# The order of a two-layer gated block's steps, written out by hand in place of a rule for the first attention

### What does this kernel compute?

```python
def _L0_xattn_ref(q, k, v, ...):            # 16 heads of width 8
    attn = softmax(einsum('bhnc,bhmc->bhnm', qh, kh) / sqrt(c_per_head))
    out = einsum('bhnm,bhmc->bhnc', attn, vh)
    return out.reshape(b, n, h * ch) @ Wo + bo

def _L0_ffn_ref(x, ...):
    logits = silu(x @ rw1 + rb1) @ rw2 + rb2      # router, then top 2 and softmax
    for e in range(8):
        out = out + we[:, None] * (silu(xf @ w1[e] + b1[e]) @ w2[e] + b2[e])

x = x + tanh(g_xattn[0]) * _L0_xattn_ref(_layernorm(x), ctx, ctx, ...)
x = x + tanh(g_ffn[0])   * _L0_ffn_ref(_layernorm(x), ...)
x = x + tanh(g_xattn[1]) * _L1_xattn_ref(_layernorm(x), ctx, ctx, fside, ...)   # one head, side term
x = x + tanh(g_ffn[1])   * _L1_ffn_ref(_layernorm(x), ...)                      # gelu experts
```

### What was edited?

The list of the first attention, made by the rule above, is written out, and the list of the experts and of the second attention, which was written out already, has many steps at other places. No step is added or taken away. In the first attention `weigh` comes one to two pairs behind its `s2` (two around a change of units), two to four score blocks of the unit after next stand between `split_max` and the next `s2`, and `put_max` stands behind some of them. Before the units, `values` of the first layer comes ahead of the first score blocks. At the end of the attention the router's `router_tanh` comes one `s2` later, and the router's `down` stands behind the second-to-last value product instead of ahead of it. In the experts and the second attention mainly `halve`, `down`, `bias2`, `turn_we`, `norm` and `root` are moved by up to a few steps.

```diff
-LEAD, AHEAD = 2, 5
-def maxima_at():
...
-def attention0(splits):
-    for n in range(UNITS * PAIRS):
-        i, p = divmod(n, PAIRS)
-        if p == PAIRS - 1 and i < UNITS - 1:
-            steps.append(("put_max", i + 1))
-        steps.append(("s2", i, p))
...
-        steps += FIRST_TILE.get((i, p), [])
...
-        steps += others.get(n, [])
-        if n:
-            steps.append(("weigh",) + divmod(n - 1, PAIRS))
-        if p == 0 and i:
-            steps.append(("keep_out", i - 1))
...
+    s1 = lambda i, c, *heads: [("s1", i, h, c) for h in heads]
     return steps + [
-        ("silu_table",), ("down", 0, -1, 0), ("weigh", 7, 5), ("weigh", 7, 6), ("keep_out", 7), ("tanh", 0), ("pick", 0, 0),
...
+        ("values", 0, 2), *s1(0, 0, 0, 2, 1), ("values", 0, 3), *s1(0, 0, 3), *s1(0, 1, 0, 2), ("keys1", 0), *s1(0, 1, 1, 3),
...
+        ("s2", 2, 4), ("weigh", 2, 2), ("s1_rest", 3, 0),
+        ("s2", 2, 5), ("s1_rest", 3, 1), ("split_max", 3), ("weigh", 2, 3), *s1(4, 0, 0), ("values", 1, 3), *s1(4, 0, 2, 1),
+            ("put_max", 3), ("weigh", 2, 4),
+        ("s2", 2, 6), *s1(4, 0, 3), ("split", 4),
+        ("s2", 3, 0), *s1(4, 1, 0), ("weigh", 2, 5), *s1(4, 1, 2), ("weigh", 2, 6), ("keep_out", 2), *s1(4, 1, 1),
+        ("s2", 3, 1), *s1(4, 1, 3),
+        ("s2", 3, 2), ("weigh", 3, 0), *s1(4, 2, 0),
+        ("s2", 3, 3), *s1(4, 2, 2), ("weigh", 3, 1), *s1(4, 2, 1), ("split", 5), *s1(4, 2, 3),
...
+        ("s2", 6, 5), ("s1_rest", 7, 1), ("weigh", 6, 3), ("split_max", 7), ("finish", "m0", (0,)), ("weigh", 6, 4), ("put_max", 7),
+        ("s2", 6, 6), ("turn", "m0", (0,)), ("split", 11), ("weigh", 6, 5),
+        ("s2", 7, 0), ("weigh", 6, 6), ("router", 0), ("keep_out", 6),
+        ("s2", 7, 1), ("weigh", 7, 0),
+        ("s2", 7, 2), ("router_tanh", 0), ("silu", 0), ("weigh", 7, 1),
+        ("s2", 7, 3),
+        ("s2", 7, 4), ("weigh", 7, 2), ("weigh", 7, 3),
+        ("s2", 7, 5),
+        ("s2", 7, 6), ("weigh", 7, 4), ("weigh", 7, 5), ("down", 0, -1, 0), ("weigh", 7, 6), ("silu_table",), ("keep_out", 7),
+            ("tanh", 0), ("pick", 0, 0),
+        *up(0, 0, 0), ("turn_out", 3), ("halve", 0, 0, 0),
...
```

More of the change, by code:

```diff
@@ L62, in pair_tiles @@
     return range(2 * p, min(2 * p + 2, KT))
-LEAD, AHEAD = 2, 5
[L67 to L73, removed]
-def maxima_at():
[L78 to L91, removed]
-def attention0(splits):
-    steps, others = [], maxima_at()
-    for n in range(UNITS * PAIRS):
-        i, p = divmod(n, PAIRS)
-        if p == PAIRS - 1 and i < UNITS - 1:
-            steps.append(("put_max", i + 1))
-        steps.append(("s2", i, p))
[L102 to L107, removed]
-        steps += FIRST_TILE.get((i, p), [])
-        if i == UNITS - 2 and p < QT:
-            steps.append(("scale_side", p))
-        steps += splits[n * len(splits) // (PAIRS * (UNITS - 1)):(n + 1) * len(splits) // (PAIRS * (UNITS - 1))]
-        steps += others.get(n, [])
-        if n:
-            steps.append(("weigh",) + divmod(n - 1, PAIRS))
-        if p == 0 and i:
-            steps.append(("keep_out", i - 1))
-    return steps
 def program():
     both, parts = tuple(range(QT)), range(len(CHUNKS))
-    splits = [("split", n) for n in range(len(SPLITS))]
     steps = [("warm", 24, 0), ("norm", "q", both), ("root", "q", both), ("finish", "q", both), ("turn", "q", both), ("keys0", 0), ("query0",)]
@@ L143, in program @@
-        *up(0, 6, 0), ("finish", "m0", (1,)), ("down", 0, 2, 0), ("turn", "m0", (1,)), ("halve", 0, 5, 0), ("down", 0, 3, 0),
-        *up(0, 7, 0), ("bias2", 0, 0), ("halve", 0, 6, 0),
-        *up(0, -1, 1), ("down", 0, 4, 0),
[L146 to L157, removed]
[3 rows of a table removed]
@@ L161, in program @@
[L161 to L166, removed]
-            ("root", "m1", (1,)), ("finish", "m1", (1,)),
@@ L168, in program @@
[L168 to L179, removed]
+        ("values", 0, 2), *s1(0, 0, 0, 2, 1), ("values", 0, 3), *s1(0, 0, 3), *s1(0, 1, 0, 2), ("keys1", 0), *s1(0, 1, 1, 3),
+            *s1(0, 2, 0), ("keys1", 1), *s1(0, 2, 2, 1), ("keys1", 2), *s1(0, 2, 3),
@@ new lines, in program @@
+        ("s1_rest", 0, 0), ("s1_rest", 0, 1), ("split_max", 0), ("keys1", 3), *s1(1, 0, 0, 2, 1), ("values", 1, 0), ("put_max", 0),
+            *s1(1, 0, 3), *s1(1, 1, 0), ("values", 1, 1),
+        ("s2", 0, 0), *s1(1, 1, 2, 1),
+        ("s2", 0, 1), *s1(1, 1, 3), *s1(1, 2, 0), ("weigh", 0, 0),
+        ("s2", 0, 2), *s1(1, 2, 2), ("weigh", 0, 1),
+        ("s2", 0, 3), *s1(1, 2, 1, 3), ("s1_rest", 1, 0), ("weigh", 0, 2),
+        ("s2", 0, 4), ("split", 0), ("s1_rest", 1, 1), ("weigh", 0, 3),
@@ new lines, in program @@
+        ("s2", 0, 5), ("split_max", 1), *s1(2, 0, 0, 2), ("put_max", 1), ("weigh", 0, 4),
+        ("s2", 0, 6), *s1(2, 0, 1, 3),
+        ("s2", 1, 0), ("weigh", 0, 5), *s1(2, 1, 0, 2), ("weigh", 0, 6), ("keep_out", 0),
+        ("s2", 1, 1), *s1(2, 1, 1), ("split", 1),
+        ("s2", 1, 2), *s1(2, 1, 3), ("weigh", 1, 0), *s1(2, 2, 0),
+        ("s2", 1, 3), *s1(2, 2, 2), ("weigh", 1, 1), ("values", 1, 2), *s1(2, 2, 1, 3),
+        ("s2", 1, 4), ("weigh", 1, 2),
+        ("s2", 1, 5), ("s1_rest", 2, 0), ("s1_rest", 2, 1), ("split_max", 2), ("weigh", 1, 3), ("split", 2), *s1(3, 0, 0, 2),
+            ("put_max", 2), ("weigh", 1, 4),
@@ new lines, in program @@
+        ("s2", 1, 6), *s1(3, 0, 1, 3),
+        ("s2", 2, 0), ("weigh", 1, 5), *s1(3, 1, 0, 2), ("weigh", 1, 6), ("keep_out", 1), *s1(3, 1, 1),
+        ("s2", 2, 1), *s1(3, 1, 3),
+        ("s2", 2, 2), ("weigh", 2, 0), *s1(3, 2, 0), ("turn_out", 0), ("split", 3),
+        ("s2", 2, 3), *s1(3, 2, 2), ("weigh", 2, 1), *s1(3, 2, 1, 3),
+        ("s2", 2, 4), ("weigh", 2, 2), ("s1_rest", 3, 0),
+        ("s2", 2, 5), ("s1_rest", 3, 1), ("split_max", 3), ("weigh", 2, 3), *s1(4, 0, 0), ("values", 1, 3), *s1(4, 0, 2, 1),
+            ("put_max", 3), ("weigh", 2, 4),
@@ new lines, in program @@
+        ("s2", 2, 6), *s1(4, 0, 3), ("split", 4),
[3 more added lines that the diff above has]
+        ("s2", 3, 3), *s1(4, 2, 2), ("weigh", 3, 1), *s1(4, 2, 1), ("split", 5), *s1(4, 2, 3),
+        ("s2", 3, 4), ("weigh", 3, 2), ("s1_rest", 4, 0),
+        ("s2", 3, 5), ("s1_rest", 4, 1), ("split_max", 4), ("weigh", 3, 3), *s1(5, 0, 0, 2), ("put_max", 4), ("weigh", 3, 4),
@@ new lines, in program @@
+        ("s2", 3, 6), *s1(5, 0, 1, 3),
+        ("s2", 4, 0), ("weigh", 3, 5), ("split", 6), *s1(5, 1, 0, 2), ("weigh", 3, 6), ("keep_out", 3),
+        ("s2", 4, 1), *s1(5, 1, 1, 3), ("weigh", 4, 0),
+        ("s2", 4, 2), ("split", 7), ("turn_out", 1), *s1(5, 2, 0),
+        ("s2", 4, 3), *s1(5, 2, 2), ("weigh", 4, 1), ("turn_attn", 0), *s1(5, 2, 1),
+        ("s2", 4, 4), *s1(5, 2, 3), ("project", 0), ("weigh", 4, 2), ("weigh", 4, 3), ("s1_rest", 5, 0),
+        ("s2", 4, 5), ("s1_rest", 5, 1), ("split_max", 5), *s1(6, 0, 0, 2), ("put_max", 5), ("split", 8),
@@ new lines, in program @@
+        ("s2", 4, 6), *s1(6, 0, 1, 3), ("weigh", 4, 4),
+        ("s2", 5, 0), ("weigh", 4, 5), ("norm", "m0", (0,)), *s1(6, 1, 0, 2), ("weigh", 4, 6), ("keep_out", 4),
+        ("s2", 5, 1), *s1(6, 1, 1, 3),
+        ("s2", 5, 2), ("weigh", 5, 0), *s1(6, 2, 0),
+        ("s2", 5, 3), *s1(6, 2, 2), ("weigh", 5, 1), *s1(6, 2, 1, 3),
+        ("s2", 5, 4), ("weigh", 5, 2), ("root", "m0", (0,)),
+        ("s2", 5, 5), ("s1_rest", 6, 0), ("s1_rest", 6, 1), ("split_max", 6), ("weigh", 5, 3), *s1(7, 0, 0), ("scale_side", 0),
+            *s1(7, 0, 2), ("put_max", 6), ("weigh", 5, 4),
@@ new lines, in program @@
+        ("s2", 5, 6), ("split", 9), *s1(7, 0, 1, 3),
+        ("s2", 6, 0), ("weigh", 5, 5), *s1(7, 1, 0, 2), ("weigh", 5, 6), ("keep_out", 5),
+        ("s2", 6, 1), *s1(7, 1, 1), ("weigh", 6, 0), *s1(7, 1, 3), ("turn_out", 2),
+        ("s2", 6, 2), *s1(7, 2, 0),
+        ("s2", 6, 3), *s1(7, 2, 2), ("weigh", 6, 1), *s1(7, 2, 1, 3),
+        ("s2", 6, 4), ("weigh", 6, 2), ("s1_rest", 7, 0), ("scale_side", 1), ("split", 10),
+        ("s2", 6, 5), ("s1_rest", 7, 1), ("weigh", 6, 3), ("split_max", 7), ("finish", "m0", (0,)), ("weigh", 6, 4), ("put_max", 7),
@@ new lines, in program @@
+        *up(0, 0, 0), ("turn_out", 3), ("halve", 0, 0, 0),
+        *up(0, 1, 0), ("turn_we", 0, 0), ("turn_attn", 1), ("halve", 0, 1, 0),
+        *up(0, 2, 0),
+        *up(0, 3, 0), ("down", 0, 0, 0), ("project", 1), ("norm", "m0", (1,)), ("halve", 0, 2, 0), ("halve", 0, 3, 0),
+        *up(0, 4, 0), ("down", 0, 1, 0), ("root", "m0", (1,)), ("bias2", 0, 0), ("finish", "m0", (1,)),
+        *up(0, 5, 0), ("halve", 0, 4, 0),
+        *up(0, 6, 0), ("down", 0, 2, 0), ("turn", "m0", (1,)),
+        *up(0, 7, 0), ("halve", 0, 5, 0), ("down", 0, 3, 0), ("halve", 0, 6, 0), ("halve", 0, 7, 0),
@@ new lines, in program @@
+        *up(0, -1, 1), ("down", 0, 4, 0),
+        *up(0, 0, 1), ("down", 0, 5, 0), ("halve", 0, -1, 1),
+        *up(0, 1, 1), ("down", 0, 6, 0), ("halve", 0, 0, 1), ("down", 0, 7, 0),
```

(29 more changed lines are left out.)

### What did one profiled run look like?

One profiled execution on the slowest core, in us unless ns is written; L12 is line 12 of the kernel. 1 busy time (PEld: TensorE's weight loads), 2 busy tenths in 40 slices (PEclk: granted clock), 3 DMA queues, 4 the chain that ended last, 5 costly groups with the idle time before them and its releaser, 6 DMA issues.

```text
span 174.7 us, 5527 instructions; the slowest of 8 cores (171.5 to 174.7 us)
## 1 busy us (share of the span) xinstructions
PE 158.2 (91%) x2240; PEld 109.2 (63%) x2240; DVE 142.4 (82%) x351; ACT 115.2 (66%) x250; POOL 118.8 (68%) x110
## 2 busy tenths in 40 slices
PE   7687999999999999899997499996999979979994
PEld 5354364555454545354553389896769749979993
DVE  1579998996989999999839868877788588889694
ACT  3163349887787877698889558587558039865950
POOL 2439209999999999999999836556531244666860
PEclk9999999999999999999999858999999999999999
DMA  5946689996315351440000000000000000000000
GB/s 112 199 132 137 152 309 358 306 302 254 112 76 188 121 178 25 164 124 0 6 0 4 0 4 0 4 0 4 2 0 4 0 2 4 0 4 0 4 19 15
DMA packets 4968, 14.50 MB, mean 83 GB/s; under 512 B 1056, under 2 KB 2160, under 8 KB 4912
## 3 DMA queue, kind: packets, MB, share of 16 engines
q1 hardware_dynamic: 4192, 13.09, 24.3%
q0 software_dynamic: 464, 0.87, 2.0%
q10 hardware_dynamic: 288, 0.20, 0.6%
HBM read 12.40 MB, written 0.13 MB: 72 GB/s over the span
## 4 chain that ended last, share of the span: by engine, by line
PE 58%; DVE 19%; POOL 8%; issue 7%; ACT 4%; DMA 3%; POOLq 0%; DVEq 0%; ACTq 0%
PE pO L769 14%; PE pB L755 8%; PE pA L724 8%; PE pA L817 7%; PE pB L799 7%; DVE mxp L988 4%; DVE probs L1040 4%; POOL probs L523 3%; PE pB L688 2%; DVE rz L1051 2%; POOL rst L467 2%; DMA first<-in_first 2%; ACT probs L592 2%; POOL eg L527 2%; PE pO L860 2%
## 5 line engine op out<-in xcount | busy, mean ns | idle before, releaser
L988 DVE TENSOR_REDUCE mxp<-pA 128x1 f32<-128x512 f32 x96 | 59.7, 684 | 3.4 <-PE pA L724 2.4
L592 ACT ACTIVATE probs<-pB 128x1024 f32<-128x1024 f32 (+1 forms) x56 | 53.6, 963 | 11.5 <-PE pB L755 11.0
L605 ACT ACTIVATE staging<-pB,rest 128x128 f32<-128x128 f32 x132 | 36.8, 378 | 15.3 <-PE pB L799 15.0
L523 POOL TENSOR_SCALAR probs<-staging 128x512 f16<-128x512 f32 x33 | 24.3, 740 | 21.4 <-ACT staging L605 19.0
L769 PE MATMUL pO<-probs,vst 128*9 128x128 f32 (+1 forms) x832 | 33.0, 274 | 1.0 <-ACT probs L592 0.7
L1040 DVE SCALAR_TENSOR_TENSOR probs<-staging,probs 128x512 f16<-128x512 f32 x33 | 24.6, 755 | 3.2 <-POOL probs L523 3.1
L817 PE MATMUL pA<-w2hi,probs 128*128 128x128 f16 (+1 forms) x264 | 26.0, 218 | 0.2 <-DVE probs L1040 0.2
L769 PEld LDWEIGHTS pO<-probs,vst 128*9 128x9 f32 (+1 forms) x832 | 17.2, 90 | 13.5 <-issue 5.4
L799 PE MATMUL pB<-y16hi,w1hi 128*128 128x128 f16 x132 | 25.6, 230 | 0.0
L799 PE MATMUL pB<-y16hi,w1lo 128*128 128x128 f16 x132 | 25.6, 229 | 0.0
L799 PE MATMUL pB<-y16lo,w1hi 128*128 128x128 f16 x132 | 25.6, 229 | 0.0
(11 more groups left out here) (170 smaller groups left out, 260.4 us busy)
## 6 DMA issues: line engine op xcount, KB each, us to landing
staging<-in_w_split SPq DMA_DIRECT2D x9, 768.0 KB, 8.0
sc<-in_side SPq DMA_DIRECT2D x2, 800.5 KB, 14.8
ctxT<-in_ctxT SPq DMA_DIRECT2D x3, 256.0 KB, 5.7
kst<-khi SPq DMA_DIRECT2D x6, 100.1 KB, 6.4
staging<-in_w_split SPq DMA_DIRECT2D x1, 528.0 KB, 6.2
staging<-in_w_split SPq DMA_DIRECT2D x1, 516.0 KB, 3.6
staging<-in_w_split SPq DMA_DIRECT2D x1, 512.0 KB, 3.6
rest<-in_rest POOLq DMA_DIRECT2D x1, 429.5 KB, 5.0
```

Of the source, the lines that this page charges most:

```text
L523: pool.tensor_scalar(hid16[k][0], hid[k], HID_SCALE[l], 0.0, ALU.mult, ALU.add).then_inc(hid_hi, 1)
L592: act.activation(halves[0], halves[1], ACT.Exp, scale=SIDE_SCALE ** 2 * HD ** -0.5).then_inc(b_done, 1)
L605: last = act.activation(hid[(n - 1) % HIDS][:, cols], bank[:, cols], ACT.Silu if l == 0 else ACT.Gelu, scale=UNSCALE, bias=rb1[:, c:c + 1] ...
L988: v.reduce_max(mxp[i % 2][:, h, c:c + 1], bank[:, 0:CHUNKS[c][1]], axis=AX.X).then_inc(a_done, 1)
```

### How fast was the old version?

| | |
|---|---|
| median of 3 runs | 176.49 us |
| the profiled execution's own time | 176.56 us |
| its span, slowest core (others from 171.5) | 174.7 us |
| TensorE busy | 158.2 us (91%) |
| VectorE busy | 142.4 us (82%) |
| ScalarE busy | 115.2 us (66%) |
| GpSimd busy | 118.8 us (68%) |
| maxima of the score blocks, VectorE, x96 | 59.7 us |
| exponentials of the pairs, ScalarE, x56 | 53.6 us |
| value products, TensorE, x832 | 33.0 us |

### What was expected?

In the first attention ScalarE, TensorE and VectorE were taken to run near full, VectorE nearest. From 176.5 us, 1.4 (attention) and 0.9 (router) come off, nothing for the experts: 174.2 us, range 172.0 to 177.0.

### What happened to the run time?

New time over old: 0.9873, so faster.

The kernel after takes 174.28 us (median of 4 runs, 173.99 to 175.09) against 176.44 us for the kernel before (176.17 to 177.5): a ratio of 0.9873, with a 95% interval of 0.9831 to 0.9915. The profiled execution spans 172.7 us on its slowest core.

What follows compares the result with a forecast made beforehand.

Steps and rivals of the forecast that it cites:

- VectorE kept fed in the attention: First attention: later value products and score blocks made ahead keep VectorE fed, about 60% of its 2.4 us waits, 1.4 us.
- The router's wait: End of first attention: earlier silu ahead of GpSimd's split and one more value product shorten TensorE's 2.19 us wait, 0.9 us.
- The strongest way to no gain: End of attention: later tanh puts silu beside the split, GpSimd holds back first halving, value products pile up; 177.0 us.
- The experts, counted as nothing: Reordered experts and second attention: no gain counted, with 1 us either way.

### Why the total was right and its three terms were wrong

**The forecast time, 174.2 us against 174.28 measured, was right by luck; its account was not.** It counted 1.4 us in the attention, 0.9 us at the router and nothing in the experts. The errors cancelled. The main cause of the measured gain is the reordered list of the experts and of the second attention: with that part alone exchanged the kernel took 173.74 us (ratio 0.9837, 0.9786 to 0.9888), with the attention's part alone 176.9 us (ratio 1.0039, 1.001 to 1.0068).

**VectorE kept fed in the attention: the mechanism was right, its place on the path was wrong.** The forecast was that 1.4 us of VectorE's waits would come off the path, and the last maximum of the scores ended 1.64 us earlier (85.82 to 84.18 us, median of the cores). The step that failed is that these waits lay on the path to the end. The second expert, the first one behind the attention's last steps, started only 0.23 us earlier (100.16 to 99.93), and two kernels with the old attention list started it at 99.59 and 99.57 us. Between the last maximum and the second expert stand a normalization, the router, its silu and the split of its result, and VectorE runs them beside GpSimd's weight splits, whose last pass ends at 98.96 us before and 98.64 us after, as the work on GpSimd is the same (68.1 us busy of the 70 from 26 to 96 us in both). The silu ends 0.55 us behind the GpSimd pass in which it starts, and 4.60 to 4.61 us ahead of the end of the last split, on each of the eight cores in both traces. I took the silu's 3.28 us on the slowest core as something that an earlier start would mend; its median over the cores rose from 2.28 to 2.94 us. The last link of the chain is a 128x1 subtraction behind the router, which ends 0.01 to 0.02 us behind GpSimd's last pass on every core of both kernels, and on which the second expert has to wait.

Shortening GpSimd's last three passes (which leaves out the low parts of some weights) showed that the gain is swallowed at this place: the kernel then took 169.69 us with the new attention list and 170.97 with the old one, and the second expert started at 96.28 and 97.53 us. So the attention's list is worth about 1.3 us there, and nothing in the kernel as it is. How much of this is the shorter pass, the earlier end of the row or the clock, these two runs don't tell apart.

**The router's wait, 0.9 us, was wrong.** The low half was ready 0.33 us earlier (96.98 to 96.65), and TensorE waited 2.08 us for it on the slowest core instead of 2.19. The forecast hoped for a silu ahead of the split. It started only 0.58 us earlier (91.68 to 91.10 us, medians), as the new list puts the tanh one exponential later, and 0.7 us inside the split's pass on every core. With the tanh put one exponential earlier that came true, and the silu took 0.69 us; but the next pass took 3.21 us beside the same split and the 128x1 subtraction 2.09 us beside the next. The low half was ready 1.34 us earlier and the second expert came only 0.22 us earlier, and the kernel took 173.94 us. The strongest way to no gain that the prediction named, the silu wholly beside the split and 177.0 us, did happen: with the attention's part alone the kernel took 176.9 us. In the whole change it was paid for by the experts.

The Trainium skill, SBUF — State Buffer, section Who interferes with whom, says that VectorE and GpSimd share one pair of ports, that a VectorE instruction with two SBUF inputs contends with a GpSimd instruction that reads SBUF, that this is an exclusive lock in which the order of issue decides who blocks, and that on trn2 `tensor_reduce` never contends. The traces agree: the silu takes 2.94 us when it starts 0.72 us after GpSimd's pass and 0.69 us when it starts 0.19 us ahead of it, while the 82 reductions beside the splits take 0.677 to 0.693 us each.

**The experts, counted as nothing with 1 us either way, were the term that was wrong most.** Alone they gave 2.9 us from the second expert to the end (73.31 to 70.43 us, medians of the cores). TensorE takes the rows of the next tile in the order of the list, and in the kernel before the step on GpSimd that normalizes them stood behind two halvings of hidden rows: TensorE stood still for 1.2 us there, on cores at full clock, and not at all with the new list. Moving that one step past two halvings in the kernel before gave 175.53 us (ratio 0.9944), the new list of the first tile's eight experts 175.02 us (ratio 0.992). The rest lies mostly in the second tile: up to the first layer's last expert sum the new list gives 2.4 us, of which the first tile's part alone gives 1.2, and 0.5 us come behind it. A second wait of the same kind, for the rows of the second attention, goes from 1.56 to 0.54 us with the whole new list and stays at 1.56 in the two kernels just named. That fits 1.0 of the remaining 1.2 us, but it wasn't tried by itself. The prediction had read no waits of that part, though they stood in the trace.

**Clock.** The two halves' gains don't add: 174.28 us with both against 173.74 with the experts' alone, within each other's intervals. In the kernel after TensorE is less busy between 84 and 100 us (10.47 us on the slowest core, against 12.77; medians 11.55 and 13.08), since it now finishes earlier and waits as long for the router. After that, six of eight cores ran at 1.2 GHz for 6.8 us and two for 3.4 us; before, two did for 6.8 us, three for 3.4 us, and three didn't. The eighth expert then starts 11.05 us after the first, against 9.83 us with the old attention. The other runs go the same way: with the new attention list and unchanged splits all eight cores showed such a stretch in three kernels out of three (one of them with the tanh put earlier; medians 11.4 to 11.6 us busy), with the old list three to five cores of eight in four kernels (13.1 to 13.3 us busy). With GpSimd's passes shortened (14.0 us busy) the clock didn't fall at the first experts on any core. That the idle time brings the lower clock is read from these numbers and not tried by itself. The Trainium skill, TensorE: Matmul & The Clock Gate, section What's actually happening, puts a gate between clock and array that gives 1.2 or 2.4 GHz, and the granted clocks here are of those two levels.

Which of the two edits in the attention, the later value products or the score blocks made ahead, brings the maxima forward was not tried; neither matters to the time here.

### What carries over to other kernels?

A stage that ends earlier is worth only what passes the next hand-over: follow the gain from milestone to milestone over all cores, and ask at each one which engine's fixed row of work it meets. Here the second expert started 1.1 to 1.6 us behind the end of GpSimd's last pass on every core, whichever attention list ran, so that only a shorter row on GpSimd could bring it forward. Where a list orders several engines, look for a short step of a latency chain (here a 0.8 us normalization) that stands behind bulk work in the queue of a third engine, and move it ahead first; one such move gave 1.0 us of the 2.9 us. A forecast should cost every rewritten part of the diff from its waits, also the part that the description doesn't name.

### What did the runs show that I had not expected?

- Very small VectorE instructions stand still beside GpSimd's large passes as well: the 128x1 subtraction `dm` took 2.09 us beside a split and 0.16 us without one.
- Moving one instruction out of such a pass moves the stall to the next one: the silu fell from 2.94 to 0.69 us and its follower rose from 1.15 to 3.21 us.
- With the attention's part alone exchanged, the last maximum ended 1.7 us earlier and the kernel was 0.4% slower (176.9 us), as its successor didn't start earlier; all eight cores were at 1.2 GHz for a while where five had been, and the mean granted clock over all executions was 0.982 instead of 0.994.
